# A two-layer graph kernel: an attention loop written out, and one layer's scores spread by TensorE instead of through DRAM

## What was changed

- C is written out: four heads in one straight body (`unroll` 4, `loops` 1) in place of two trips of two.
- B's scores: TensorE multiplies, for each head and tile, a weight tile whose 128 columns all are the score column with the identity, which puts the score row on all 128 partitions in PSUM (banks 0 to 2 for head 0, 3 to 5 for head 1). VectorE's maxima read it there. The turned rows, their copy, store and load are gone.
- The two groups of `x @ Wu` at the end of A's stage are gone from there; 13 groups stand before B's attention, with the rows of maxima turned after the first 8 and the two bias products after groups 9 and 11; the last 7 are cut into 14 halves (3 of the 6 tiles of 128 input features each), one after each of 14 of the 20 steps.

```diff
-C = Conv("c", [0, 1, 2], 4, 192, 384, 8, 2, 2, True, 1)
+C = Conv("c", [0, 1, 2], 4, 192, 384, 8, 4, 1, True, 1)
...
-U_EARLY, U_PQ, U_BEFORE = 2, 10, 14
-U_AFTER_STEP = {1: 14, 4: 15, 7: 16, 10: 17, 13: 18, 16: 19}
+U_PQ, U_BEFORE = 8, 13
+
+U_AFTER_STEP = {i: (U_BEFORE + n // 2, n % 2) for n, i in enumerate([0, 1, 2, 4, 5, 6, 8, 9, 10, 12, 13, 14, 16, 17])}
...
-B2_AFTER = [5, 7]
+B_PQ = 2
+B2_AFTER = [9, 11]
...
-        sbc_b = carve(work, 0, 2 * NP).rearrange("p (h n) -> p h n", h=2)
+        sbc_b = ps[:, 0:2 * 3 * 512].rearrange("p (h n) -> p h n", h=2)[:, :, 0:NP]
...
-            return 3 + g if g < U_EARLY else 6 + g % 2
+            return 6 + g % 2
...
-                    if c is B:
-                        wub_load()
-                    sp.wait_ge(srow_c, ci)
-                    sp.dma_start(srow_d[12 * ci:12 * ci + c.RH, :], rows_of(c)[0:c.RH, :]).then_inc(srow_out, 16)
-                    sp.wait_ge(srow_out, 16 * ci)
+                    if c is not B:
+                        sp.wait_ge(srow_c, ci - 1)
+                        sp.dma_start(srow_d[12 * ci:12 * ci + c.RH, :], rows[0:c.RH, :]).then_inc(srow_out, 16)
+                        sp.wait_ge(srow_out, 16 * (ci - 1))
...
-                    for r in range(min(2, c.R)):
+                    for r in range(min(2, c.R) if c is not B else 0):
                         s_load(r)
+                    if c is B:
+                        wub_load()
...
+            def u_half(g, part):
+
+                t, q = g // 2, g % 2
+                if q == 0 and part == 0:
+                    pe.wait_ge(xt_in[t % U_RING], 16 * (t // U_RING + 1))
+                if g >= 2 and part == 0:
+                    pe.wait_ge(u_ev, g - 1)
+                for j in range(part * DT // 2, (part + 1) * DT // 2):
+                    last = mm(bank(u_bank(g), 384), xt_tile[t % U_RING][:, j, :], wu_half[q][:, j, :],
+                              start=(j == 0), stop=(j == DT - 1), skip_group_check=True)
+                if part:
+                    last.then_inc(u_mm, 1)
+
             def u_group(g):
...
+                u_half(g, 0)
+                u_half(g, 1)
...
-                    pe.wait_ge(u_ev, U_EARLY)
+                    pe.wait_ge(pq_ready, B_PQ)
...
-                        u_group(U_AFTER_STEP[i])
+                        u_half(*U_AFTER_STEP[i])
...
-                    turn_rows(sd_done, ci, sd, c.RH, srow_t)
-                    for g in range(U_EARLY, U_BEFORE):
+
+                    pe.wait_ge(sd_done, ci)
+                    for h in range(c.heads):
+                        for t in range(T):
+                            at = h * 3 * 512 + t * P
+                            last = mm(ps[:, at:at + P], sd[:, t, h:h + 1].broadcast_to([P, P]), identf[:, :], start=True, stop=True)
+                        last.then_inc(srow_t, 1)
+                    pe.wait_ge(u_diag, 1)
+                    for g in range(U_BEFORE):
...
-            pe.wait_ge(u_diag, 1)
-            pe.wait_ge(*sems[A].saved.at(5 * T))
-            for g in range(U_EARLY):
-                u_group(g)
...
-                    copy_rows(srow_t, ci, c.RH, srow_c)
...
-                        if i - 2 in U_AFTER_STEP:
-                            u_fetch(U_AFTER_STEP[i - 2])
+                        if i - 2 in U_AFTER_STEP and U_AFTER_STEP[i - 2][1]:
+                            u_fetch(U_AFTER_STEP[i - 2][0])
...
-                    dve.wait_ge(*s.s_in[r % 2].at(16 * (r // 2 + 1)))
+                    if c is not B:
+                        dve.wait_ge(*s.s_in[r % 2].at(16 * (r // 2 + 1)))
...
+                            if c is B and n == 0:
+                                dve.wait_ge(srow_t, h + 1)
```

More of the change, by code:

```diff
@@ L433, in __init__ @@
                 self.saved = shared["saved"].layer(0 if c is B else c.heads * T)
-                self.s_in = [q.layer(16 * ring_share(c.R, i, 2)) for i, q in enumerate(rings["s_in"])]
+                self.s_in = [q.layer(0 if c is B else 16 * ring_share(c.R, i, 2)) for i, q in enumerate(rings["s_in"])]
                 self.w_in = [q.layer(0 if c is A else 16 * ring_share(len(c.pieces), i, 2)) for i, q in enumerate(rings["w_in"])]
@@ L937, in _ @@
             end_phase(pe, 0)
-            def u_group(g):
[L941 to L949, removed]
+            def u_half(g, part):
[9 more added lines that the diff above has]
+                    last.then_inc(u_mm, 1)
+            def u_group(g):
+                u_half(g, 0)
+                u_half(g, 1)
             def bias_product(h):
@@ L1011, in layer @@
                 if c is B:
-                    turn_rows(sd_done, ci, sd, c.RH, srow_t)
-                    for g in range(U_EARLY, U_BEFORE):
+                    pe.wait_ge(sd_done, ci)
[6 more added lines that the diff above has]
+                    for g in range(U_BEFORE):
                         if g == U_PQ:
-                            turn_rows(pq_ready, ci + 1, pq, 2 * c.RH, pq_t)
+                            turn_rows(pq_ready, B_PQ, pq, 2 * c.RH, pq_t)
                         u_group(g)
@@ L1440, in layer @@
                                 act.wait_ge(y_out, 16 * T)
-                            copy_rows(srow_t, ci, c.RH, srow_c)
+                            copy_rows(srow_t, ci + 1, c.RH, srow_c)
                         if n == c.pq_rows_at:
```

## The computation

```python
def gat_conv(x, src, dst, W, a_src, a_dst, bias, H, C, n):       # layers 1 and 2
    h = (x @ W).reshape(n, H, C)
    s_src = (h * a_src).sum(-1)
    s_dst = (h * a_dst).sum(-1)
    e = leaky_relu(s_src[src] + s_dst[dst], 0.2)
    emax = segment_max(e, dst, n)
    ee = exp(e - emax[dst])
    alpha = ee / segment_sum(ee, dst, n)[dst]
    return segment_sum(alpha[:, :, None] * h[src], dst, n).reshape(n, H * C) + bias
...
    out1 = gat_conv(x_norm, src, dst, W1, a_src1, a_dst1, b1, 4, 192, N)
    out2 = gat_conv(out1, src, dst, W2, a_src2, a_dst2, b2, 2, 96, N)
    return concatenate([x, out2], -1) @ Wu + bu
...
    # layers 3 and 4, rgat_conv: the same with one W per edge type
    xr = einsum('nd,rdf->rnf', x, W)
    alpha = leaky_relu(xr[etype, dst] @ q + xr[etype, src] @ k, 0.2)
```

## Baseline

| what | before |
|---|---|
| time, median of 3 runs | 2024.58 us (2023.91 to 2025.8) |
| time of the profiled execution | 2023.67 us |
| its span | 2021.9 us |
| granted TensorE clock, mean | 0.961 |
| PE (TensorE) busy | 1844.6 us, 91% |
| DVE (VectorE) busy | 1489.0 us, 74% |
| ACT (ScalarE) busy | 717.1 us, 35% |

### Profiler output for the unedited kernel

One profiled execution on the slowest core, in us unless ns is written; L12 is line 12 of the kernel. 1 busy time (PEld: TensorE's weight loads), 2 busy tenths in 40 slices (PEclk: granted clock), 3 DMA queues, 4 the chain that ended last, 5 costly groups with the idle time before them and its releaser, 6 DMA issues. The chain is left out here.

```text
span 2021.9 us, 23595 instructions
## 1 busy us (share of the span) xinstructions
PE 1844.6 (91%) x7830; PEld 1276.3 (63%) x7831; DVE 1489.0 (74%) x2741; ACT 717.1 (35%) x1203; POOL 19.6 (1%) x38
## 2 busy tenths in 40 slices
PE   5789978589989899999699979998999989999997
PEld 3445534389944455555599979998655545555554
DVE  7869867699656653999699969996136017988896
ACT  5758955444213321111243424343311112323331
POOL 0000001000000000000000000000000000000000
PEclk9889989889989999999899989999999999999999
DMA  6200039641062326453221121211156427677764
GB/s 161 77 5 25 29 146 302 208 146 57 19 180 89 124 79 231 134 204 107 98 84 56 58 75 56 84 56 60 61 193 206 184 88 247 215 249 252 253 217 162
DMA packets 148952, 266.80 MB, mean 132 GB/s; under 512 B 11647, under 2 KB 118006, under 8 KB 145498
## 3 DMA queue, kind: packets, MB, share of 16 engines
q1 hardware_dynamic: 109002, 201.40, 30.0%
q10 hardware_dynamic: 36560, 49.66, 7.2%
q0 software_dynamic: 3264, 14.16, 2.5%
HBM read 209.46 MB, written 55.71 MB: 131 GB/s over the span
## 5 line engine op out<-in xcount | busy, mean ns | idle before, releaser
L1089 PE MATMUL ps<-work 128*128 128x193 f32 (+1 forms) x3200 | 533.3, 330 | 45.7 <-DVE work L1839 45.7
L1089 PEld LDWEIGHTS ps<-work 128*128 128x128 f32 x3200 | 532.4, 192 | 47.1 <-issue 47.1
L1039 PE MATMUL ps<-work 128*128 128x384 f32 (+2 forms) x1440 | 474.6, 490 | 6.0 <-ACT work L1297 2.6
L1039 PEld LDWEIGHTS ps<-work 128*128 128x128 f32 x1440 | 273.8, 191 | 198.4 <-issue 18.1
L1112 PE MATMUL ps<-work 128*128 128x384 f32 (+1 forms) x1050 | 341.6, 488 | 10.4 <-DVE work L1945 10.4
L1458 ACT ACTIVATE work<-work,s 128x1280 f32<-128x1280 f32 x160 | 217.7, 1362 | 286.2 <-DVE work L1833 286.2
L1112 PEld LDWEIGHTS ps<-work 128*128 128x128 f32 x1050 | 199.9, 190 | 152.1 <-issue 13.0
L1833 DVE SCALAR_TENSOR_TENSOR work<-work,sd 128x1280 f32<-128x1280 f32 x160 | 247.3, 1547 | 40.6 <-PE ps L1089 24.9
L1839 DVE SCALAR_TENSOR_TENSOR work<-work,counts 128x1280 f32<-128x1280 f32 x160 | 237.6, 1485 | 4.2 <-ACT work L1458 4.0
L1605 DVE TENSOR_SCALAR work<-work,winoff 125x480 bf16<-125x480 f16 x480 | 157.7, 397 | 0.1
L865 PE MATMUL ps<-work 125*128 125x480 bf16 x480 | 116.4, 392 | 33.3 <-ACT work L1202 16.2
(11 more groups left out here) (220 smaller groups left out, 1534.4 us busy)
## 6 DMA issues: line engine op xcount, KB each, us to landing
work<-hs_d SPq DMA_DIRECT2D x75, 960.0 KB, 5.3
work<-pqrow_d SPq DMA_DIRECT2D x18, 1280.0 KB, 6.5
work<-nomask_d SPq DMA_DIRECT2D x70, 320.0 KB, 3.3
nomask_d<-work SPq DMA_DIRECT2D x40, 320.0 KB, 6.3
hx_d<-work ACTq DMA_DIRECT2D x60, 192.0 KB, 1.9
work<-hx_d SPq DMA_DIRECT2D x120, 96.0 KB, 1.9
hs_d<-counts ACTq DMA_DIRECT2D x45, 192.0 KB, 2.0
feat<-srow_d SPq DMA_DIRECT2D x3, 2560.0 KB, 12.3
```

Of the source, the lines that this page charges most:

```text
L1039: last = mm(bank(n % 4 if i else n % 2, cols), xT[:, j, t * P:(t + 1) * P], wv[:, j, :], start=(j == 0), stop=(j == DT - 1))
L1089: last = mm(sums_at(c, t, u), xe[i % RING][:, t * P:(t + 1) * P], hx[:, i % RING, 0:1 + c.width], start=(r == 0 and k == 0 and t % TB == 0 ...
```

## Timing with the edit

Change in run time: -1.2%.

The changed kernel took 1999.85 us (median of 4 runs, 1997.63 to 2004.2) where the kernel before took 2025.19 us beside it: a ratio of 0.9876, 95% interval 0.9858 to 0.9895. That is 25.3 us or 1.2% less, and a ratio of 1 lies outside the interval. The profiled execution took 1997.63 us.

The account below looks back on a forecast made before the run. TensorE was taken to bound most of the span, so idle time leaving its timeline was summed: 2024.6 - 12.5 (second layer) - 12.2 (third attention) = 2000 us, 8 in 10 between 1995 and 2007.

Parts of the forecast that it names:

- third attention: Third attention, between its two trips: TensorE's 12.34 us standstill goes whole once written out, 12.2 us in the sum.
- second layer: From the first layer's end to the second's: it ends near 681 instead of 693.76, 12.5 us in the sum.
- TensorE, no longer VectorE, is the limit: Second layer, once exponents start near 598: TensorE's work sets the pace, first attention step about 610 instead of 619.60.
- the spreading: Head of the second layer: TensorE putting score rows on all partitions in PSUM, put at 4 us of its work.
- VectorE's ring of three buffers: Second layer's attention, 20 steps and 14 halves, about 71 us: VectorE's three buffers just keep up with TensorE.
- Nothing downstream refills either gain: Behind the second layer and the third attention: both stretches end in a barrier, so both gains last, 12.5 and 12.2 us.
- its own 13 us: Second layer's end: near 681 where it was 693.76, 13 us before the allowance for a low clock.
- the 1 to 2 us allowed for a low clock: Second layer: 1 to 2 us of its 13 us set aside for a low TensorE clock after the first idle.
- the first mask's load: Start of the second layer's maxima: this load holds them until near 554.5, in place of 570.42.

## Review

### Why the prediction was right, and where its reason was not

I predicted 2000 us from two gains, 12.2 us in the third attention and 12.5 us in the second layer. The time was 1999.85 us, 25.3 us less. The first reason holds. For the second gain I gave two reasons in one breath, and only one of them was needed.

- **Third attention: right, a little small.** I said that the 12.34 us that TensorE stood still between the two trips goes whole. Written out, the attention took 395.12 us against 408.89 us: 13.8 us. The 1.4 us more are the restart: after the gap TensorE's granted clock was 0.50, which is 1.2 GHz, for the first 3.6 us of the second trip. With this part alone the kernel took 2009.75 us, 14.2 us less than before. So this is the larger half of the gain, and its main cause is the gap at the loop's end.
- **Second layer: the size was right, one of its two reasons was not.** I said that the two early groups of `x @ Wu` (a side product of TensorE, cut into 20 groups of about 3.9 us) no longer hold the end of the first layer, that the scores never leave the chip, and that with both the maxima start 16 us earlier. They started 15 us earlier (8.8 us after the first layer's last product, 23.8 before). But with the scores sent through DRAM again, no early groups and the halves as in the change (the rows of maxima and the bias products stood where they were before), the kernel took 1999.08 us, no slower, and the layer ended only 1.2 us later, about as much as two traces of the same code differ (1.0 us). The main cause is the place of the early groups. With nothing but these two moved from behind the first layer into the second, and the third attention written out, the kernel took 1999.88 us, 9.9 us less than with the third attention alone, clear of both intervals; the layer ended 139.9 us after the first layer's last product, against 148.1 with the third attention alone, 147.1 before and 135.5 with the whole change. Behind the first layer the two groups held the barrier of all engines, so the score rows were turned 3.8 us later, and TensorE stood 9.8 us later on for want of the maxima. How these parts share the gain between them was read from the traces; no run separates them.
- **The step that was not needed** was to hold that the scores must stay on the chip. My own sum said that after the change "TensorE, no longer VectorE, is the limit", and it added up TensorE's work from the barrier on; in it the spreading stands only as a cost. That is why the sum came out. Making VectorE earlier still buys next to nothing then, and the spreading costs TensorE time: 6.33 us where I had put 4 and where turning the rows costs 2.29 us. With whole groups between the attention's steps the spread scores made the layer 4.6 us longer than scores through DRAM (144.5 against 139.9 us); the times go the same way (2008.16 against 1999.88 us), though their intervals overlap. Only with the halves are the two even.
- **The halves (the last seven groups, each cut in two): right in kind, small in effect.** They took 6.36 us of TensorE's waiting out of the second layer's attention, as I expected of VectorE's ring of three buffers; all of its 70.22 us are busy. But with the early groups moved and the scores through DRAM the halves brought the layer's end 3.2 us forward, the next norm only 1.3 us, and the time from 1999.88 to 1999.08 us, which is within the noise.
- **"Nothing downstream refills either gain" was wrong** by 2.3 us. The last half stands one step later than the last whole group did, so SyncE's last loads end later than the last product; TensorE then waits 1.97 us at the barrier instead of 1.36 and runs the next product in 4.54 us instead of 2.85. Of the 11.7 us by which the layer got shorter, some 9.4 us were left at the first operation of the next norm.
- **Luck in the total.** The sum took 12.5 us for the second layer, where its own 13 us less the 1 to 2 us allowed for a low clock make 11 to 12; 11.7 us was measured. The third attention gave 1.6 us more than forecast and the second layer kept 3 us less; with the rest of the kernel 3.3 us shorter in the profiled execution, which I take for scatter, the total came close. Each part measured alone gave 14.2 and 7.9 us, 22 us together.
- **Smaller terms.** The first maximum waited for TensorE's spreading, not for the first mask's load as I had said. A maximum read from PSUM came every 1.41 us, as from SBUF; I had allowed 1.5. The Trainium skill, "VectorE: DVE Perf Modes", in the section on the TRN2 errata, gives VectorE 120 cycles and the columns (divided by the perf mode's multiplier, if there is one) for an operation from PSUM and 58 and the columns from SBUF, at 0.96 GHz, so that PSUM would be some 65 ns slower each (an estimate from that page); these traces do not show it for this operation.

### What to carry to other kernels

Before a long path is shortened, ask which engine ends the stage once it is shorter. Here moving two groups of products across a barrier was worth 8.2 us in the trace and 9.9 us in time, and the new way for the scores nothing that stands clear of the scatter, because TensorE had become the limit and the new way used TensorE. Filler work just ahead of a barrier delays every engine behind it, so it belongs after the barrier, in the gap where its engine would otherwise wait, and in pieces small enough that the next step's data is ready when a piece ends. When several things change at once, take each out by itself: the sum can be right while one of its reasons is idle.

### What the runs showed of the hardware

- A short wait at a barrier can cost the clock. Granted TensorE clock of the first product behind the second layer, before (a wait of 1.36 us ahead of it) and then after (1.97 us); columns: us, PE busy with count, granted clock, DMA share, GB/s.

```profile
695.12:698.00 2.88, 2.85 (x8) 1.00 0.98 355
```

```profile
681.86:686.50 4.64, 4.54 (x8) 0.63 1.04 412
```

  The product is the same; after the longer wait part of it runs at the lower of the two levels (1.2 and 2.4 GHz). Eight kernels were traced: the four with halves wait 1.97 to 2.10 us there and take 4.05 to 4.54 us for the product, the four with whole groups wait 1.36 us and take 2.85 us. What decides between them these runs do not show.
- A store of 10 KB took 5.84 us to the load that waits for it in the kernel before, while ScalarE's queue moved 864 packets, and 3.88 us in the kernel with the early groups moved, while that queue moved none. Three kernels with the early groups took 5.70 to 6.16 us, two without them 3.15 to 3.88 us. The Trainium skill, "DMA: Bandwidth & Descriptors", in the section "Issuing engines are not separate DMA queues", says that transfers run on the same 16 engines and interleave whichever engine issued them; the traffic in these traces fits that, and no run isolates it.
